# Value-weight product of a latent attention kernel: two 64x64 blocks in place of one 128x128 product

## The chip, the cores and the metric

The kernel runs on one core of one Trainium2 chip, as one launch. The metric is device time in microseconds (us), lower is better. The kernel before takes 921.04 us, the median of three runs (920.78 to 921.74).

## The reference, cut to what matters

One layer of a perceiver: 8 batches of 64 latent tokens (width 256) attend to a context of 1601 tokens per batch, then to themselves, then pass a gated feed-forward block.

```python
def _L0_xattn_ref(Q, K, V, WQ, WK, WV, WO, bO):      # K = V = ctx_1024 (8, 1601, 256)
    q = (Q @ WQ).reshape(N, ql, 16, 64)              # 16 heads of 64
    k = (K @ WK).reshape(N, kl, 16, 64)
    v = (V @ WV).reshape(N, kl, 16, 64)
    compat = jnp.einsum('nqhk,nlhk->nhql', q, k) / math.sqrt(64)
    weights = jax.nn.softmax(compat, axis=3)
    attn = jnp.einsum('nhqk,nkhv->nqhv', weights, v).reshape(N, ql, 16 * 64)
    return attn @ WO + bO

x = x + _L0_xattn_ref(_layernorm(x), ctx_1024, ctx_1024, ...)
x = x + _L0_attn_ref(_layernorm(x), ...)                        # self attention
x = x + _L0_ffn_ref(_layernorm(x), ...)                         # gated feed-forward
```

What the change touches is the last product of the cross attention, by head: (weights @ context) @ WV. The kernel never forms v for the whole context. It first takes the weighted sum of the raw context, 256 wide, and multiplies that by the head's own 64 columns of WV.

## The kernel before, in words

The cross attention runs as 64 steps, one for each of 8 batches and 8 tiles of two heads (`step(b, t, ...)`, L1089). The partition axis of a step holds 2 heads x 64 queries = 128 rows: head 0's queries in rows 0 to 63, head 1's in rows 64 to 127. The first and the last batch are written out, the six between them are one loop.

Within a step TensorE (PE) issues, in this order:

- four groups of transposes of this step's exponentials (`probs_transposes`, L1031), and between them the four chunks of the next step's scores (`scores_chunk`, L1046: six matmuls of 400 or 402 columns each, operands rounded to the float32r type). After the third group come two transposes of the finished output of the step before (`o_transposes`, L1054);
- `by_wv` for the step before (L1061): the value-weight product. Its stationary operand is a 128x128 block of WV (128 of the 256 input features by the two heads' 128 columns), its moving operand a 128x128 block of the transposed output oT (the same features by 2 x 64 queries), two matmuls accumulating in one PSUM bank, MISC, both float32;
- the weighted sum over the 13 blocks of the context (L1139 and L1141 for each block), with `q_by_wk` (L1037), which prepares the query of the step after next, in the midst of it, after the fifth block.

The product of `by_wv` is 128x128: two heads' value columns by two heads' queries. Only its two diagonal 64x64 blocks are heads with their own queries, and only these are read: `heads_low` on ScalarE (L484) copies partitions 0 to 63, columns 0 to 63; `heads_high` on VectorE (L745) copies partitions 64 to 127, columns 64 to 127.

The order on each engine is fixed by the program; engines meet through semaphores. `by_wv` waits for `ot_copied` (ScalarE has moved oT out of PSUM) and its last matmul raises `vp_filled`, for which the two copies wait; these raise `vp_low` and `vp_high`, for which `q_by_wk` waits, since it writes the same bank.

A float32 matmul of the program leaves two weight loads and two matmuls in the trace (the 128 matmuls of `by_wv` give 256 rows of each kind). A float32r matmul leaves one of each.

Later, in the self attention, two helpers use a part of the array: `self_scores` (L1263) has 64 stationary columns and writes partitions 0 to 63 for eight tiles, then 64 to 127 for eight; `self_heads` (L1277) has 64 contraction rows. Both are float32 with 128 moving columns. The products around them (`product`, L966) are float32r with the full array.

Of the kernel before, what the change touches and what calls it, by code (L numbers as in the profile page):

```python
# [12 lines left out]
P = 128  # L13
# [4 lines left out]
def perceiver_layer(nc, x, ctx, WQ, WK, WV, WO, bO, q_w, q_b, k_w, k_b, v_w, v_b, l_w, l_b,  # L18
# [11 lines left out]
    KD = D // P  # L30
    NT = HD // P
    DH = P // 2
# [29 lines left out]
    def sb(name, shape, dt=F32, at=None):  # L62
        n = 4
        for s in shape[1:]:
            n *= s
        n = (n + 31) // 32 * 32
        if at is None:
            at = place[0]
            place[0] += n
        return nc.alloc_sbuf_tensor_at(name, shape, dt, offset=at)  # L70
# [28 lines left out]
    WVs = sb("WVs", [P, KD, HD])  # L99
# [13 lines left out]
    oT = sb("oT", [P, KD, P])  # L113
# [44 lines left out]
    with ExitStack() as es:  # L158
        ps = es.enter_context(nc.psum_tensor("ps", [P, 8, 512], F32))
        SC, TP, ACC, MISC = 0, 4, 6, 7  # L160
# [800 lines left out]
        def _(pe):  # L961
# [95 lines left out]
            def by_wv(t, g):  # L1057

                pe.wait_ge(ot_copied, g + 1)
                for k in range(KD):  # L1060
                    ins = pe.matmul(ps[:, MISC, 0:P], WVs[:, k, t * P:(t + 1) * P], oT[:, k, :],  # L1061
                                    start=(k == 0), stop=(k == KD - 1))
                ins.then_inc(vp_filled, 1)

            for t in range(3):
# [23 lines left out]
            def step(b, t, first, last):  # L1089
# [32 lines left out]
                if before:  # L1122
                    by_wv(pt, g - 1)
# [70 lines left out]
            pe.wait_ge(ring_freed, t_base(NB - 1, NT - 1, True) + NG)  # L1194
            attention_weights(4)
            by_wv(NT - 1, G - 1)
            for n in range(5, 7):
                attention_weights(n)
# [185 lines left out]
```

## Time and profile before

| | |
|---|---|
| median of three runs | 921.04 us (920.78 to 921.74) |
| profiled execution, first to last instruction (span) | 918.6 us |
| what lies between the two | 2.4 us (the page gives the profiled execution no other time than its span) |
| PE matmul busy | 899.7 us, 98% |
| PE weight load busy | 842.7 us, 92% |
| VectorE / ScalarE / GpSimd busy | 57% / 48% / 14% |
| granted TensorE clock, mean | 0.998 of 2.4 GHz |

A row of groups names line, engine, operation, the tensors written and read, `rows*columns` of the array that the instruction uses, and the moving operand's shape, with a count, busy time and the mean of one in ns. A row of the timeline has the start in us from the span's start, the time from the first start to the last end, and how many instructions it merges. A matmul's end is modelled: its record is longer than the distance to the next one, since matmuls are pipelined. So what one matmul costs the stream is read from distances between starts: in a row that merges n of them, (length - length of one) / (n - 1). A matmul that comes first after a pause has a longer record than its neighbours, by the time in which it still waits for its weights; its effective start is the start plus that excess.

### The profile page before, as it was taken

What the parts mean: (1) busy time and instruction counts of PE and PEld (TensorE: products, weight loads), DVE (VectorE), ACT (ScalarE), POOL (GpSimd) and SP (SyncE); (2) the same over time, 40 slices, a digit from 0 to 9 for tenths busy, and PEclk for the clock granted to TensorE, in tenths of its full rate; (3) what the DMA queues carried; (4) which work ended last, traced back from release to release, by engine and by line L of the source; (5) the groups of instructions that cost most, each with busy time, mean ns of one, the idle gap of its engine ahead of it and who ended that gap; (6) DMA issues with size and microseconds to landing.
All of it is one profiled execution on the core that took longest, in us unless ns stands there. A gap on an engine that the chain in (4) does not pass through costs nothing.

```text
span 918.6 us, 16003 instructions
## 1 busy us (share of the span) xinstructions
PE 899.7 (98%) x5978; PEld 842.7 (92%) x5978; DVE 526.5 (57%) x1068; ACT 441.3 (48%) x999; POOL 126.3 (14%) x51
## 2 busy tenths in 40 slices
PE   6999999999999999999999999999999999999988
PEld 5899999999999999999999999999999998888988
DVE  7655555555555555565556555655555555778885
ACT  5544544444444544454445444544454444555552
POOL 6600030002100130004000400040000002380000
PEclk9999999999999999999999999999999999999999
DMA  7100020002000100010002000100004001130000
GB/s 243 74 1 1 1 72 1 1 1 73 0 0 0 71 0 0 0 71 0 0 0 71 0 0 0 39 32 0 0 0 138 1 1 47 58 116 1 2 1 24
DMA packets 14193, 26.17 MB, mean 28 GB/s; under 512 B 2760, under 2 KB 12240, under 8 KB 13136
## 3 DMA queue, kind: packets, MB, share of 16 engines
q1 hardware_dynamic: 11504, 25.18, 7.9%
q10 hardware_dynamic: 2656, 0.53, 0.3%
q8 instruction: 23, 0.38, 0.2%
q14 instruction: 10, 0.08, 0.0%
HBM read 25.18 MB, written 0.52 MB: 28 GB/s over the span
## 4 chain that ended last, share of the span: by engine, by line
PE 93%; DVE 5%; ACT 1%; issue 1%; DMA 0%; DVEq 0%
PE ps L1046 31%; PE ps L1139 21%; PE ps L1141 11%; PE ps L1031 10%; PE ps L966 7%; PE ps L1037 3%; PE ps L1061 3%; PE ps L1021 2%; PE ps L1054 2%; PE ps L1263 1%; PE ps L1341 1%; DVE heads L881 1%; PE ps L1277 1%; DVE xn L657 1%; DVE fp L813 1%
## 5 line engine op out<-in xcount | busy, mean ns | idle before, releaser
L1046 PE MATMUL ps<-ctxT,qp 128*128 128x400 f32 (+1 forms) x1536 | 334.0, 358 | 0.2
L1139 PE MATMUL ps<-ctxs,probsT 128*128 (+2 forms) x832 | 309.5, 409 | 0.0
L1046 PEld LDWEIGHTS ps<-ctxT,qp 128*128 128x128 f32 x1536 | 264.2, 189 | 4.8 <-DVE ctxT L699 1.9
L1141 PE MATMUL ps<-ctxs,probsT 128*128 (+2 forms) x832 | 231.9, 279 | 0.0
L706 DVE TENSOR_TENSOR probsT<-ps,probsT 128x512 fp32r<-128x512 f32 (+1 forms) x256 | 150.2, 588 | 126.6 <-ACT probsT L456 125.5
L1139 PEld LDWEIGHTS ps<-ctxs,probsT 128*128 128x128 f32 (+1 forms) x832 | 156.6, 188 | 29.3
L456 ACT ACTIVATE probsT<-ps 128x512 fp32r<-128x512 f32 (+1 forms) x256 | 132.0, 516 | 86.9 <-PE ps L1031 86.1
L1141 PEld LDWEIGHTS ps<-ctxs,probsT 128*128 128x128 f32 (+1 forms) x832 | 157.3, 189 | 0.0
L1031 PE MATMUL ps<-ident,probs 128*128 128x128 f32 (+1 forms) x832 | 132.8, 273 | 2.2 <-issue 1.2
L1031 PEld LDWEIGHTS ps<-ident,probs 128*128 128x128 f32 (+1 forms) x832 | 102.1, 140 | 11.9 <-issue 1.8
L466 ACT ACTIVATE probs<-ps,negmax 128x1200 f32<-128x1200 f32 x64 | 80.8, 1262 | 61.1 <-DVE negmax L727 61.1
L351 POOL CAST ctxs<-raw 128x3072 f32 (+3 forms) x16 | 25.2, 1575 | 516.7 <-PE ps L1141 501.4
L720 DVE TENSOR_REDUCE rowmax<-ps 128x1 f32<-128x1200 f32 x64 | 89.5, 1398 | 2.2 <-PE ps L1046 2.2
L732 DVE TENSOR_TENSOR rowsum<-expsum 128x1 f32<-128x1 f32 x64 | 15.7, 246 | 112.7 <-ACT probs L468 112.6
L740 DVE SCALAR_TENSOR_TENSOR o_sb<-ps,rinv,o_lo 128x256 f32<-128x256 f32 x64 | 31.0, 484 | 78.9 <-ACT o_lo L475 78.9
L475 ACT ACTIVATE o_lo<-ps,rinv 128x256 f32<-128x256 f32 x64 | 30.4, 475 | 80.3 <-PE ps L1141 79.5
L356 POOL TENSOR_TENSOR ctxs<-raw,ctxs 128x3072 f32 (+3 forms) x16 | 60.3, 3772 | 2.5 <-POOL ctxs L351 1.1
L480 ACT ACTIVATE oT<-ps 128x256 f32<-128x256 f32 x64 | 24.7, 386 | 64.5 <-PE ps L1054 64.5
L699 DVE TENSOR_TENSOR ctxT<-ps,ctxT 128x512 fp32r<-128x512 f32 (+1 forms) x64 | 35.7, 572 | 26.5 <-ACT ctxT L450 26.2
L484 ACT ACTIVATE headsT<-ps 64x64 f32 (+1 forms) x64 | 13.9, 217 | 73.4 <-PE ps L1061 73.4
L450 ACT ACTIVATE ctxT<-ps 128x512 fp32r<-128x512 f32 (+1 forms) x64 | 32.1, 506 | 31.1 <-PE ps L1021 30.3
L1061 PE MATMUL ps<-oT,WVs 128*128 128x128 f32 x256 | 38.9, 274 | 0.4 <-ACT oT L480 0.4
(101 smaller groups left out, 936.4 us busy)
## 6 DMA issues: line engine op xcount, KB each, us to landing
raw<-in_ctx_dram SPq DMA_DIRECT2D x8, 1536.0 KB
WKs<-in_L_xattn_WK_dram SPq DMA_DIRECT2D x4, 256.0 KB, 5.1
WQs<-in_L_xattn_WQ_dram SPq DMA_DIRECT2D x4, 256.0 KB, 6.1
WVs<-in_L_xattn_WV_dram SPq DMA_DIRECT2D x1, 1024.0 KB, 11.9
nat<-in_L_attn_q_w_dram SPq DMA_DIRECT2D x1, 1024.0 KB, 5.4
nat<-in_L_attn_k_w_dram SPq DMA_DIRECT2D x1, 1024.0 KB, 8.0
nat<-in_L_attn_v_w_dram SPq DMA_DIRECT2D x1, 1024.0 KB, 10.3
WOs<-in_L_xattn_WO_dram SPq DMA_DIRECT2D x1, 1024.0 KB, 5.1
```

Source lines behind the costliest of these rows:

```text
L356: pool.tensor_tensor(ctxs[0:rows, b % 2, j0:j1, 1, :], raw[0:rows, j0:j1, :], ctxs[0:rows, b % 2, j0:j1, 0, :].bitcast(F32), ALU.subtract) ...
L456: act.activation(probsT[0:rows, 0, j0:j1, :].rearrange("p j n -> p (j n)"), ps[0:rows, ring_bank(i), 0:(j1 - j0) * P], ACT.Copy).then_inc( ...
L466: act.activation(probs[:, par, 0:CL].rearrange("p (c n) -> p c n", c=NC - 1), ps[:, SC:SC + NC - 1, 0:CW], ACT.Exp, bias=negmax[:, par:par ...
L699: dve.tensor_tensor(ctxT[:, 1, :, j0 * P:j0 * P + w], src, ctxT[:, 0, :, j0 * P:j0 * P + w].bitcast(F32), ALU.subtract).then_inc(ring_free ...
L706: dve.tensor_tensor(probsT[0:rows, 1, j0:j1, :].rearrange("p j n -> p (j n)"), ps[0:rows, ring_bank(i), 0:(j1 - j0) * P], probsT[0:rows, 0 ...
L720: dve.tensor_reduce(rowmax[:, par, 0:1], ps[:, SC:SC + NC - 1, 0:CW], AX.XY, ALU.max)
L966: ins = pe.matmul(out, left(a, k), right(c, k), start=(k == 0 and a + c == 0), stop=(k == n - 1 and a == 1))
L1031: ins = pe.transpose(ps[0:r, ring_bank(i), c:c + P], probs[:, t % 2, j * P:j * P + r], ident[:])
L1046: ins = pe.matmul(ps[:, SC + n, 0:w], qp[:, a, k, :], ctxT[:, c, k, n * CW:n * CW + w], start=(r == 0), stop=(r == len(order) - 1))
L1061: ins = pe.matmul(ps[:, MISC, 0:P], WVs[:, k, t * P:(t + 1) * P], oT[:, k, :], start=(k == 0), stop=(k == KD - 1))
L1139: pe.matmul(ps[:, ACC, :], probsT[0:r, 0, j, :], ctxs[0:r, b % 2, j, :, :].rearrange("p a d -> p (a d)"), start=(j == 0), stop=False)
L1141: ins = pe.matmul(ps[:, ACC, 0:D], probsT[0:r, 1, j, :], ctxs[0:r, b % 2, j, 0, :], start=False, stop=(j == NJ - 1))
```

## The change

Each of the two matmuls of `by_wv` (one for each half k of the 256 features) becomes two: for lo = 0 and lo = 64 the stationary operand is the 64 columns of WV of one head, the moving operand the 64 queries of the same head, and the output the 64x64 block at partitions and columns lo to lo + 63 of the same bank. The two other blocks of the bank, which nobody reads, are no longer computed. The order is k = 0 low, k = 0 high, k = 1 low, k = 1 high. The last of the four raises `vp_filled`. No other instruction is changed, and none moves: the four stand where the two stood on PE.

```diff
                 pe.wait_ge(ot_copied, g + 1)
                 for k in range(KD):
-                    ins = pe.matmul(ps[:, MISC, 0:P], WVs[:, k, t * P:(t + 1) * P], oT[:, k, :],
-                                    start=(k == 0), stop=(k == KD - 1))
+                    for lo in (0, DH):
+                        ins = pe.matmul(ps[lo:lo + DH, MISC, lo:lo + DH], WVs[:, k, t * P + lo:t * P + lo + DH],
+                                        oT[:, k, lo:lo + DH], start=(k == 0), stop=(k == KD - 1))
                 ins.then_inc(vp_filled, 1)
```

Here P is 128, DH 64 and KD 2.

## Rows read from the trace of the kernel before

**Rows 1.** The page: PE's busy time, then the chain that ended last.

```profile
PE 899.7 (98%) x5978; PEld 842.7 (92%) x5978; DVE 526.5 (57%) x1068; ACT 441.3 (48%) x999; POOL 126.3 (14%) x51
...
PE 93%; DVE 5%; ACT 1%; issue 1%; DMA 0%; DVEq 0%
```

**Rows 2.** One batch: window, length, each engine's busy us (instructions), clock, DMA.

```profile
215.00:309.00 94.00, 94.00 (x606) 88.21 (x607) 50.27 (x103) 44.53 (x103) 10.69 (x4) 1.00 0.05 18
```

**Rows 3.** Waits of PE: line and releaser, total us, times, longest.

```profile
PE ps L1031 <- DVE probsT L706: 1.0, 1, 1.0
...
PE ps L1061 <- ACT oT L480: 0.4, 1, 0.4
```

**Rows 4.** Groups by line and form: the value-weight product.

```profile
L1061 PE MATMUL ps<-oT,WVs 128*128 128x128 f32 x256 | 38.9, 274 | 0.4 <-ACT oT L480 0.4
```

**Rows 5.** Timeline of PE and its weight loads around one value-weight product.

```profile
463.77 0.34 PE L1046 MATMUL ps<-ctxT,qp 128*128 128x402 f32 x1
463.95 0.60 PE L1061 MATMUL ps<-oT,WVs 128*128 128x128 f32 x4
464.28 0.19 PEld L1139 LDWEIGHTS ps<-ctxs,probsT 128*128 128x128 f32 x1
464.31 0.48 PE L1139 MATMUL ps<-ctxs,probsT 128*128 x1
...
464.74 0.40 PE L1139 MATMUL ps<-ctxs,probsT 128*128 x1
```

**Rows 6.** Timeline: from the whole array to 64 columns, twice to L1263.

```profile
824.25 0.52 PE L966 MATMUL ps<-xnT,wp 128*128 128x256 f32 x3
824.62 0.28 PE L966 MATMUL ps<-xnT,wp 128*128 128x256 f32 x1
824.82 0.19 PEld L1263 LDWEIGHTS ps<-q,kT 128*64 128x64 f32 x2
824.84 0.31 PE L1263 MATMUL ps<-q,kT 128*64 128x128 f32 x1
...
859.68 0.27 PE L1277 MATMUL ps<-att,v 64*128 64x128 f32 x1
859.88 0.13 PEld L1263 LDWEIGHTS ps<-q,kT 128*64 128x64 f32 x1
...
859.88 0.32 PE L1263 MATMUL ps<-q,kT 128*64 128x128 f32 x1
```

**Rows 7.** Timeline: from 64 columns back to the whole array, twice.

```profile
830.61 0.27 PE L1263 MATMUL ps<-q,kT 128*64 128x128 f32 x1
830.81 0.30 PEld L966 LDWEIGHTS ps<-wp,xnT 128*128 128x128 f32 x2 [0.17 <-issue]
...
865.67 0.27 PE L1263 MATMUL ps<-q,kT 128*64 128x128 f32 x1
865.87 0.39 PE L966 MATMUL ps<-wp,heads 128*128 128x256 f32 x1
```

**Rows 8.** Timeline of L1263: around a change of half, and after it.

```profile
826.18 0.66 PE L1263 MATMUL ps<-q,kT 128*64 128x128 f32 x8
...
826.57 1.15 PE L1263 MATMUL ps<-q,kT 128*64 128x128 f32 x9
```

**Rows 9.** Timeline: float32 transposes of 65 moving columns, in two batches.

```profile
498.20 0.22 PE L1021 MATMUL ps<-ident,raw 65*128 65x65 f32 x1
...
498.26 0.23 PE L1021 MATMUL ps<-ident,raw 65*128 65x65 f32 x1
...
592.97 0.28 PE L1021 MATMUL ps<-ident,raw 65*128 65x65 f32 x2
```

**Rows 10.** Timeline: the two copies behind the product, and the next user of the bank.

```profile
464.68 0.22 ACT L484 ACTIVATE headsT<-ps 64x64 f32 x1 [1.35 <-PE ps L1061]
...
464.99 0.23 DVE L745 COPY headsT<-ps 64x64 f32 x1
...
466.02 0.30 PEld L1037 LDWEIGHTS ps<-qbd,WKT 128*128 128x128 f32 x2
```

## The prediction

> **What bounds the kernel now.** I read the page first. PE is busy for 98% of the span, and 93% of the chain that ended last is PE's own work [rows 1]. Busy time alone proves little, since matmul ends are modelled, so the next view is one batch of the cross attention by engine: in a stretch of 94.00 us PE is busy for 94.00, VectorE for 50, ScalarE for 45 [rows 2]. Then the list of what PE waited for: in the whole cross attention no wait recurs by step. The value-weight product itself waited 0.4 us, once, and the one wait for the transposes' ring was 1.0 us [rows 3]. So a nanosecond added to PE's stream in a step is a nanosecond of the span, and one taken out is gained.
>
> The product has 256 rows of matmuls, 64 products of 4 [rows 4]. In the timeline of one of them the reader should see a stream without a seam [rows 5]: the four stand (0.60 - 0.27)/3 = 0.11 us apart, and the weights of the next line are loading at 464.28, as the fourth matmul starts (463.95 + 3 x 0.11). From the start of the last scores matmul (463.77) to the effective start of the first weighted sum (464.31, plus 0.48 - 0.40, the excess of its record over the second one's, is 464.39) pass 0.62 us: 0.18 for that scores matmul, 4 x 0.11 for the product. The product costs 0.44 us a step, 28 us in 64 steps.
>
> **The change part by part.** Four loads and matmuls of the trace (two per float32 matmul) become eight, with 64 stationary and 64 moving columns each. Three terms follow.
>
> *Inside the product.* A float32 matmul of 128 moving columns follows the one before by 0.11 us [rows 5], one of 65 columns by 0.06 [rows 9]. So 0.06 us for 64 columns is an estimate from these two. Whether eight of them take 8 x 0.06 depends on whether the two halves of the array run side by side. The self attention's scores use 64 columns, first the low half, then the high half. Within a half the matmuls stand (1.15 - 0.27)/8 = 0.11 us apart; around a change of half, eight of them stand (0.66 - 0.27)/7 = 0.056 apart [rows 8]. That is two streams at 0.11 each, interleaved: the high half starts some three matmuls before the low half is through. So halves do overlap, and a change of half costs nothing. In the new product the half changes after every two rows, so I take two streams of four at 0.06, the second one slot behind: from the first to the last start 4 x 0.056 = 0.22 us. The lower end is both streams together, 3 x 0.056 = 0.17; the upper end is no overlap, 7 x 0.06 = 0.42.
>
> *Going in.* Before the product and after it PE works with the whole array. The trace has such a change. From a 256-column matmul at 824.62, whose kind stand (0.52 - 0.28)/2 = 0.12 apart, the first 64-column matmul starts effectively at 824.84 + (0.31 - 0.27) = 824.88, which is 0.26 later: 0.14 too late. Its weight load starts only at 824.82, 0.20 after the last matmul's start, while in a seamless stream it starts with it. The second case, from 64 rows to 64 columns, gives 859.88 + 0.05 - 859.68 = 0.25 against 0.11: again 0.14 [rows 6]. So the product's first matmul comes 0.18 + 0.14 = 0.32 after the last scores matmul.
>
> *Going out.* From the last 64-column matmul at 865.67 the next full one starts effectively at 865.87 + (0.39 - 0.28) = 865.98, 0.31 later instead of 0.11, so 0.20 too late. The other case shows the same pause before the weight load, 830.81 - 830.61 = 0.20 [rows 7]. These ended on a 128-column matmul; ours ends on 64 columns, so 0.06 + 0.20 = 0.26, and 0.31 as upper end if the pause counts from the start. The waits that the program has at these places don't explain the pause: the product's neighbour L1139 stands behind waits too, and its weights load without one [rows 5].
>
> The first page to weigh is the Trainium skill's "TensorEngine Tiling (Array Packing)". Its section on theoretical speedup promises up to twice the rate where the stationary side is 64 wide or less. By that alone the product would fall from 0.44 to 0.22 us. The section on key properties of the same page says "Changing tiling mode (not just tile) drains the TensorE", without a price; rows 6 and 7 agree and give the price.
>
> *The sum.* A step goes from 0.62 to 0.32 + 0.22 + 0.26 = 0.80 us, +0.18. In 62 steps PE is the bound throughout; of the last two products one follows a wait and one stands among the weight transposes, and I count neither. 62 x 0.18 = 11 us. Against the profiled execution: 918.6 + 11 = 929.6 us of span; the median of the runs lies 2.4 us above the span, so 932 us. The same with the lower ends, 0.32 + 0.17 + 0.26 = 0.75: +8 us, 929.
>
> *What else the change touches.* Half the multiplications of the product go, but a matmul's time goes with its moving columns, so that is contained above. The copies behind the product end at 465.22, and the next user of the bank loads weights at 466.02 [rows 10]. They wait for the last of the eight, and the pause of the way out lies behind that, so their cover of 0.8 us grows a little. If it were gone, q_by_wk would wait on PE, at full price. Nothing moves on ScalarE, VectorE or the DMA queues, and both vector engines get slack.
>
> **The rivals.**
>
> *A: the halves run one after the other.* Both write one PSUM bank, MISC, whereas the scores' two halves met in different banks; no row shows two halves in one bank. Then 0.32 + 0.42 + 0.26 = 1.00, +0.38 a step, 62 x 0.38 = 24 us: 945. Against it: different partitions, and the overlap of rows 8.
>
> *B: a load is not hidden behind the matmul of its own half,* so that load (0.05) and matmul (0.06) follow each other, 0.11 a row: 0.32 + 7 x 0.11 + 0.31 = 1.40, +0.78, 62 x 0.78 = 48 us: 969. For it speaks only that at 859.88 the load and the effective start of its matmul are 0.05 apart [rows 6]. Against it: the weights for L1139 load as L1061 still runs [rows 5], and eight rows in 0.66 us [rows 8] leave no room for it. A fourth loss, a pause at each change of half, would land near here too, and rows 8 speak against it.
> The skill's "TensorE: Matmul & The Clock Gate", in the section on packing small matmuls, has a rule by which B would come about: weight loads overlap matmuls in flight only when the row group differs, and our halves share all rows. The loads in rows 5 contradict it as a general rule.
>
> *C, the other side: the change of mode costs nothing here,* because the pauses of rows 6 and 7 belong to their places and not to the mode. With none, and with halves side by side, 0.18 + 0.22 + 0.11 (the next full weight load) = 0.51 against 0.62: 62 x -0.11 = -7 us, 914. It decides if the two pauses together stay under that 0.11 us. With none and the halves in turn, 0.18 + 0.42 + 0.11 = 0.71, +6 us, 927. Against it: four changes in rows 6 and 7, four times 0.20 us between the last matmul's start and the next instruction. The doubling that the first page promises, in full, would be 62 x -0.22 = -14 us, 907; the trace has no place where it came without the pauses.
>
> *D: nothing to be seen,* because the product was hidden or gains and pauses cancel. The first is against rows 2 and 3; the second needs pauses of 0.11 us in all, where rows 6 and 7 come to 0.14 + 0.15 (0.26 - 0.11).
>
> **How the numbers follow.** The forecast (929 to 936, with halves partly overlapped up to 940) has 0.62, A 0.20, B with its kin 0.07, C in full 0.05, C with the halves in turn 0.03, D 0.03. A measurement of this kernel can tell about 0.2%, some 1.8 us, from no change. Faster by more: 0.05 of C and a little of D, 0.06. Within: 0.03. Slower: 0.91. The range leaves out B and the fast end of C and takes in A with its longer way out (0.32 + 0.42 + 0.31 = 1.05, +27, 948): 926 to 948. The point is the likeliest, 932.
>
> **What the new profile would show.** The product's line with 512 matmul rows in place of 256, of form 128*64. Before each first one of them a weight load some 0.26 us after the start of the last scores matmul; after the last a pause of about 0.1 to 0.15 us before L1140 (the old L1139) loads. From first to last start 0.22 (forecast), 0.42 (A) or 0.77 (B). A batch, now 592.97 - 498.20 = 94.77 us from one transposed tail block to the next [rows 9], would be 8 x 0.18 = 1.4 us longer. The prediction is wrong if weight loads run into the product without a pause (C), or if the eight rows stand 0.06 or more apart.

## The result, and the profile after

The changed kernel takes 931.15 us, the median of four runs (929.54 to 931.70), against 920.98 before (four runs too): a ratio of 1.0106, 95% interval 1.0093 to 1.0119. It is slower by 10.2 us, as forecast (932).

The page of the kernel after, the lines that answer to [rows 1], shows that PE still fills the span and the chain.

```profile
span 927.3 us, 16515 instructions
...
PE 908.1 (98%) x6234; PEld 830.9 (90%) x6234; DVE 526.0 (57%) x1068; ACT 440.9 (48%) x999; POOL 126.2 (14%) x51
...
PE 92%; DVE 5%; ACT 1%; issue 1%; DMA 0%; ACTq 0%; DVEq 0%
```

One batch, from one transposed tail block to the next, answers to [rows 2, 9]. The columns are those of rows 2, and the two lines of the timeline bound another batch.

```profile
216.23:312.23 96.00, 95.97 (x644) 87.39 (x643) 50.73 (x104) 45.15 (x104) 10.68 (x4) 1.00 0.05 17
```

```profile
504.21 0.28 PE L1021 MATMUL ps<-ident,raw 65*128 65x65 f32 x2
...
600.21 0.28 PE L1021 MATMUL ps<-ident,raw 65*128 65x65 f32 x2
```

A batch takes 96.00 us instead of 94.77: +1.23, or 0.154 a step. Over 64 steps that is 9.8 us, and the first scores of the self attention do start 10.0 us later, at 834.83 where they started at 824.84 [rows 6]. The medians differ by 10.2.

```profile
834.83 6.05 PE L1264 MATMUL ps<-q,kT 128*64 128x128 f32 x64
```

The profiled spans differ by less, 927.3 - 918.6 = 8.7. The rest of the kernel is the same program in both. Its matmuls come 10.0 us later in the kernel after until 884.98 (894.98 there), and 8.7 us later from 893.87 (902.57) on. Between the two, the granted clock fell in the profiled execution of before: behind a stretch in which PE was busy for 1.71 of 4.00 us, two windows have a mean of 0.72 and 0.86, so a part of them ran at 1.2 GHz in place of 2.4 (columns as in rows 2, the clock is the third figure from the end). The execution after has no such fall; its mean clock over the span is 1.000.

```profile
880.00:884.00 4.00, 1.71 (x15) 1.47 (x13) 3.79 (x11) 3.39 (x9) 0.00 (x0) 1.00 0.00 0
884.00:888.00 4.00, 3.84 (x23) 3.85 (x24) 1.89 (x6) 0.20 (x1) 0.00 (x0) 0.72 0.00 0
888.00:892.00 4.00, 4.00 (x31) 4.00 (x31) 2.35 (x9) 1.96 (x4) 0.00 (x0) 0.86 0.00 0
```

Now the product itself. The timeline of the kernel after, around one of them, answers to [rows 5]; the line numbers behind the product are one higher than before. The rows x2, x6 and x1 are the first two, the last six and the last one of the x8.

```profile
469.31 0.34 PE L1046 MATMUL ps<-ctxT,qp 128*128 128x402 f32 x1
...
469.58 0.31 PEld L1062 LDWEIGHTS ps<-oT,WVs 128*64 128x64 f32 x8 [0.26 <-issue]
469.58 0.45 PE L1062 MATMUL ps<-oT,WVs 128*64 128x64 f32 x8
...
469.58 0.28 PE L1062 MATMUL ps<-oT,WVs 128*64 128x64 f32 x2
...
469.69 0.34 PE L1062 MATMUL ps<-oT,WVs 128*64 128x64 f32 x6
...
469.81 0.22 PE L1062 MATMUL ps<-oT,WVs 128*64 128x64 f32 x1
...
469.96 0.19 PEld L1140 LDWEIGHTS ps<-ctxs,probsT 128*128 128x128 f32 x1
469.97 0.50 PE L1140 MATMUL ps<-ctxs,probsT 128*128 x1
...
470.42 0.40 PE L1140 MATMUL ps<-ctxs,probsT 128*128 x1
```

The loads of the product wait until 469.58, 0.27 us after the start of the last scores matmul, with the weight loader idle for 0.26. The first matmul's record is 0.27 long (the longest of the group below) where a settled one takes 0.22, so it starts effectively at 469.63. The first two records together fill 0.28, so the second starts within 0.01 us of the first: the low half and the high half of a pair start together. The last of the eight starts at 469.81, 0.18 later. The starts of the last six lie within 0.34 - 0.22 = 0.12 us: three such pairs, 0.058 apart. The next full weight load comes at 469.96, 0.15 after the last matmul's start, and the weighted sum starts effectively at 469.97 + 0.50 - 0.40 = 470.07. From 469.31 to 470.07 are 0.76 us where before there were 0.62 [rows 5]. In all the steps the loader sits idle ahead of L1062 for 15.4 us in 63 places, with no engine named as the cause:

```profile
L1062 PEld LDWEIGHTS ps<-oT,WVs x512: 132/138/138, 50.7 to 797.2; 128*64 128x64 f32 x171
L1062 PE MATMUL ps<-oT,WVs x512: 222/222/271, 50.7 to 797.2; 128*64 128x64 f32 x171
...
  issue: 15.4, 63
```

### The profile page after: what moved, and what is told of

It is laid out like the page before. It is cut to its first block, busy times and chain, and to the rows that moved or that the text cites. A ratio compares the mean times of both kernels' runs of the same rounds, so it can differ in the third digit from the quotient of the medians.

```text
span 927.3 us, 16515 instructions
## 1 busy us (share of the span) xinstructions
PE 908.1 (98%) x6234; PEld 830.9 (90%) x6234; DVE 526.0 (57%) x1068; ACT 440.9 (48%) x999; POOL 126.2 (14%) x51
## 4 chain that ended last, share of the span: by engine, by line
PE 92%; DVE 5%; ACT 1%; issue 1%; DMA 0%; ACTq 0%; DVEq 0%
PE ps L1046 30%; PE ps L1140 22%; PE ps L1142 11%; PE ps L1031 10%; PE ps L966 6%; PE ps L1037 3%; PE ps L1062 3%; PE ps L1021 2%; PE ps L1054 2%; PE ps L1264 1%; PE ps L1342 1%; DVE heads L881 1%; PE ps L1278 1%; DVE xn L657 1%; DVE fp L813 1%
## 5 line engine op out<-in xcount | busy, mean ns | idle before, releaser
L1046 PE MATMUL ps<-ctxT,qp 128*128 128x400 f32 (+1 forms) x1536 | 333.6, 358 | 0.2
L1140 PE MATMUL ps<-ctxs,probsT 128*128 (+2 forms) x832 | 313.9, 414 | 0.0
L1046 PEld LDWEIGHTS ps<-ctxT,qp 128*128 128x128 f32 x1536 | 263.8, 189 | 4.9 <-DVE ctxT L699 1.9
L1142 PE MATMUL ps<-ctxs,probsT 128*128 (+2 forms) x832 | 233.6, 281 | 0.0
L1140 PEld LDWEIGHTS ps<-ctxs,probsT 128*128 128x128 f32 (+1 forms) x832 | 156.5, 188 | 34.8
L1031 PE MATMUL ps<-ident,probs 128*128 128x128 f32 (+1 forms) x832 | 132.5, 272 | 2.3 <-issue 1.3
L1031 PEld LDWEIGHTS ps<-ident,probs 128*128 128x128 f32 (+1 forms) x832 | 102.6, 140 | 10.9 <-issue 1.9
L1037 PE MATMUL ps<-qbd,WKT 128*128 (+1 forms) x256 | 38.7, 273 | 0.0
```

The costliest lines, as they stand in the source:

```text
L1031: ins = pe.transpose(ps[0:r, ring_bank(i), c:c + P], probs[:, t % 2, j * P:j * P + r], ident[:])
L1037: ins = pe.matmul(ps[:, MISC, k * P:(k + 1) * P], WKT[:, t, k * P:(k + 1) * P], qbd[:, t, b, :], start=True, stop=True)
L1046: ins = pe.matmul(ps[:, SC + n, 0:w], qp[:, a, k, :], ctxT[:, c, k, n * CW:n * CW + w], start=(r == 0), stop=(r == len(order) - 1))
L1140: pe.matmul(ps[:, ACC, :], probsT[0:r, 0, j, :], ctxs[0:r, b % 2, j, :, :].rearrange("p a d -> p (a d)"), start=(j == 0), stop=False)
L1142: ins = pe.matmul(ps[:, ACC, 0:D], probsT[0:r, 1, j, :], ctxs[0:r, b % 2, j, 0, :], start=False, stop=(j == NJ - 1))
```

## The experiments

The theory to be tested: the time lies in two pauses, one at each change between the whole array and the half arrays, paid per change and not per row; inside, the halves run side by side. The rivals: it is the rows that cost (eight for four); the halves don't overlap; the pauses belong to the place of the product or to its waits.

### One half alone

```diff
-                    for lo in (0, DH):
+                    for lo in (0,):
```

> The changed kernel without the high block: only the even heads' 64x64 product is computed, the odd heads' result is left out. Four loads and matmuls a step instead of eight, and the same two changes of mode. Theory (the time is two pauses of about 0.14 us at the change of mode, and the two halves run side by side, 7 ns apart): a step goes from 0.319 + 0.182 + 0.253 = 0.754 us to 0.319 + 3 x 0.058 + 0.253 = 0.746, so 64 x -0.008 = -0.5 us, 930 to 931.5. Rival (each added row costs its own slot, 0.03 to 0.06 us): 4 rows less are 0.12 to 0.24 us a step, 916 to 923.

Measured: 930.71 us, ratio to before 1.0095 (1.0078 to 1.0112). Half of the product's work is gone (the odd heads' result is left out), and the time is that of the changed kernel within the noise. The timeline of one product:

```profile
457.16 0.34 PE L1046 MATMUL ps<-ctxT,qp 128*128 128x402 f32 x1
457.43 0.45 PE L1062 MATMUL ps<-oT,WVs 128*64 128x64 f32 x4
457.80 0.50 PE L1140 MATMUL ps<-ctxs,probsT 128*128 x1
```

Four rows take the 0.45 us that eight took, and the pauses stand at the same places. The second half is free; what costs is the visit.

### Half by half

```diff
-                for k in range(KD):
-                    for lo in (0, DH):
+                for lo in (0, DH):
+                    for k in range(KD):
```

> The changed kernel with the order low k=0, low k=1, high k=0, high k=1: four rows of one half, then four of the other. Theory (halves overlap as far as the queue looks ahead, three to four rows, as in the scores of the self attention): the four of the high half start 0.06 to 0.18 us after the low ones, the product takes 0.19 to 0.36 in place of 0.18, 931 to 942. Rival (halves overlap freely whatever the order): 931. Rival (they overlap only where neighbours alternate): 7 x 0.058 = 0.41, +0.23 a step, 946.

Measured: 931.68 us, ratio 1.0102 (1.0085 to 1.0118). The time lies at the foot of the theory's range (931 to 942) and on the first rival's 931, so the rows have to decide. Its eight rows are through in 0.46 us, as against 0.45. This is the first rival, and not my theory's delay of 0.06 to 0.18 us:

```profile
460.22 0.46 PE L1062 MATMUL ps<-oT,WVs 128*64 128x64 f32 x8
```

So four rows of one half ahead don't hold up the first row of the other.

### The same number of rows on the whole array

```diff
-                for k in range(KD):
-                    ins = pe.matmul(ps[:, MISC, 0:P], WVs[:, k, t * P:(t + 1) * P], oT[:, k, :],
-                                    start=(k == 0), stop=(k == KD - 1))
+                for lo in (0, DH):
+                    for k in range(KD):
+                        ins = pe.matmul(ps[:, MISC, lo:lo + DH], WVs[:, k, t * P:(t + 1) * P],
+                                        oT[:, k, lo:lo + DH], start=(k == 0), stop=(k == KD - 1))
```

> The kernel before with the same number of rows as the changed one but no change of mode: 128 stationary columns, the 128 moving columns cut into two matmuls of 64 each, low then high; everything is computed as before. Theory (the pauses belong to the change of mode; with the whole array a row takes as long as the load of 128 columns, 0.107): no pause before or after the product, 8 rows at 0.11, 0.88 us instead of 0.44, 64 x 0.44 = 28 us, 949. Rival (a row's time is its moving columns): 8 x 0.06, 921 to 923. Rival (the pauses come from the number of rows or from the waits there): pauses here too, 0.28 a step more than either of the two.

Measured: 946.77 us, ratio 1.0272 (1.0255 to 1.0289), close to the theory's 949. The rows show no pause on either side. The product starts at 455.42, which is 0.18 after the last of the three scores matmuls (454.88 + 2 x 0.18), and the weights of L1140 load at 456.20, as the last of the eight rows of the product is running.

```profile
454.88 0.70 PE L1046 MATMUL ps<-ctxT,qp 128*128 128x402 f32 x3
455.42 1.00 PE L1062 MATMUL ps<-oT,WVs 128*128 128x64 f32 x8
```

```profile
456.20 0.19 PEld L1140 LDWEIGHTS ps<-ctxs,probsT 128*128 128x128 f32 x1
```

Eight rows with the same waits at the same place leave no gap, so neither the rows nor the place make the pauses. It shows too what the half arrays are worth: with 128 stationary columns a row takes 0.11 us even if only 64 columns move (the second of the eight follows the first after 0.06, the others follow after 0.11).

### Two visits instead of one

The high block moves behind the first pair of the weighted sum; all eight rows are still computed. The diff is cut to the place of the second visit.

```diff
                     ins = pe.matmul(ps[:, ACC, 0:D], probsT[0:r, 1, j, :], ctxs[0:r, b % 2, j, 0, :],
                                     start=False, stop=(j == NJ - 1))
+                    if j == 0 and before:
+                        by_wv_high(pt)
```

> The changed kernel with its product cut in two: the low block (k = 0, 1) where the product was, the high block one weighted-sum pair later. The same eight loads and matmuls, twice as many changes of mode. Theory (pauses per change): the first visit 0.319 + 3 x 0.058 + 0.253 = 0.75 as with the low block alone, the second adds 0.14 + 0.17 + 0.25 = 0.57 us a step, 64 x 0.57 = 36 us: 967. Rival (no price for a change, only the overlap of the halves is lost): 4 x 0.058 = 0.23 a step more, 946. Rival (the time is that of the rows): 931.

Measured: 965.16 us, ratio 1.0469 (1.0445 to 1.0493). That is 34 us above the changed kernel where the theory said 36, and far from the rivals. The second visit (L1069) looks like the first:

```profile
453.47 0.45 PE L1062 MATMUL ps<-oT,WVs 128*64 128x64 f32 x4
453.84 0.50 PE L1147 MATMUL ps<-ctxs,probsT 128*128 x1
454.18 0.28 PE L1149 MATMUL ps<-ctxs,probsT 128*128 x1
454.39 0.45 PE L1069 MATMUL ps<-oT,WVs 128*64 128x64 f32 x4
454.76 0.50 PE L1147 MATMUL ps<-ctxs,probsT 128*128 x1
```

### Four steps in one visit

If the price is per visit, the products of several steps in one visit should share it. The transposed outputs of four steps get their own places, and the bank takes four products at 64 columns each. The diff is cut to the product.

```diff
             def by_wv(t, g):
+                if (t + 1) % GN:
+                    return
                 pe.wait_ge(ot_copied, g + 1)
-                for k in range(KD):
-                    for lo in (0, DH):
-                        ins = pe.matmul(ps[lo:lo + DH, MISC, lo:lo + DH], ...)
+                for s in range(GN):
+                    n = t + 1 - GN + s
+                    for k in range(KD):
+                        for lo in (0, DH):
+                            ins = pe.matmul(ps[lo:lo + DH, MISC, s * DH:(s + 1) * DH],
+                                            WVs[:, k, n * P + lo:n * P + lo + DH],
+                                            oT_slot(s)[:, k, lo:lo + DH], start=(k == 0), stop=(k == KD - 1))
                 ins.then_inc(vp_filled, 1)
```

> The changed kernel's product, but done for four steps at once: the transposed outputs of four steps are kept, and every fourth step computes the four products of two 64x64 blocks in one visit to the half arrays, 16 visits instead of 64; the copies take four tiles at once. Theory (pauses per visit): a visit takes 0.319 + 15 x 0.058 + 0.007 + 0.253 = 1.45 us where the kernel before takes 0.18 + 16 x 0.11 = 1.94 for four products: 16 x -0.49 = -8 us against the kernel before, 913. Rival (the pauses come per product, from its waits or its place): 64 of them stay, 931. Rival (the time is that of the rows): 931.

Measured: 917.39 us, ratio 0.9946 (0.9929 to 0.9962): faster than the kernel before by half a per cent, and 4 us short of the theory's 913. The visit itself is as forecast (461.54, the start of the last scores matmul, to 462.99 is 1.45; the row below merges the last three scores matmuls, 0.18 apart):

```profile
461.18 0.70 PE L1068 MATMUL ps<-ctxT,qp 128*128 128x402 f32 x3
461.81 0.45 PE L1088 MATMUL ps<-oT,WVs 128*64 128x64 f32 x8
462.09 0.87 PE L1088 MATMUL ps<-oT_more,WVs 128*64 128x64 f32 x24
462.89 0.50 PE L1167 MATMUL ps<-ctxs,probsT 128*128 x1
...
463.34 0.40 PE L1167 MATMUL ps<-ctxs,probsT 128*128 x1
```

The rest is in the waits of the weight loader (line, releaser, total us, times, longest): in the steps that have no product now, what stood behind it comes too early. In seven batches the next context's transposes (L1043) wait for the ring, and in six the weighted sum (L1167) for its first group.

```profile
PEld ps L1043 <- DVE probsT L724: 3.0, 7, 0.4
...
PEld ps L1167 <- DVE probsT L724: 2.0, 6, 0.3
```

### Four steps in one go, without the halves

The same grouping with four full products of the kernel before (`ps[:, MISC, s * P:(s + 1) * P]`).

> The grouping of four steps without the halves: four full 128x128 products of the kernel before in one go every fourth step. No change of mode, 16 x 0.11 us as before. Theory (the gain of the grouping by four is that of the half arrays): no gain here, and the two waits that the grouping exposed show too, 0.33 us at the step that takes the next batch's first transposes and 0.37 at the last step of a batch, 7 times each, +5 us: 926. Rival (the gain comes from grouping itself, fewer copies and waits): 917 as with the halves.

Measured: 924.00 us, ratio 1.0028 (1.0018 to 1.0038). It lies above the kernel before, by somewhat less than forecast, and not at 917: grouping alone costs the uncovered waits (3.0 us in seven places and 2.1 in six, as with the halves), so the 0.8% between this and the grouping with halves (1.0028 and 0.9946, some 7 us) are the half arrays'.

### Eight steps in one visit: where to put it

The visit stands at the last step of a batch (`t = 7`, with the products of steps 7, 0, ..., 6).

> The halves for eight steps at once, once a batch, at the last step of the batch, where the grouping by four left a wait of 0.37 us uncovered. Theory: a visit takes 0.319 + 31 x 0.058 + 0.007 + 0.253 = 2.38 us where the kernel before takes 0.18 + 32 x 0.11 = 3.70 for eight products: 8 x -1.32 = -10.6 us; the wait at the step before (the second transposes of the next batch's context, 0.33 us, 7 times) stays uncovered, +2.3: 913. If the pauses were per product: 931.

Measured: 916.15 us, ratio 0.9949 (0.9930 to 0.9968), 3 us above the theory. A wait that I had not expected costs 4.1 us: transposes of the exponentials (L1062 of this kernel, L1031 of the one before) wait for the query that VectorE finishes at L739. It is not quite new, since the kernel before has it for 1.3 us in all.

```profile
PEld ps L1031 <- DVE qp L713: 1.3, 6, 0.2
```

```profile
PEld ps L1062 <- DVE qp L739: 4.1, 6, 0.7
PEld ps L1052 <- DVE probsT L732: 3.0, 7, 0.4
```

The timeline around one of the six waits shows what the query stands behind:

```profile
500.41 0.89 DVE L774 COPY headsT<-ps 64x64 f32 x2 [0.83 <-PE ps L1097]
...
509.80 6.83 POOL L376 TENSOR_TENSOR ctxs<-raw,ctxs 128x3072 f32 x1 [0.18 <-POOL ctxs L371]
...
515.51 1.13 DVE L758 TENSOR_TENSOR rowsum<-expsum 128x1 f32<-128x1 f32 x1 [2.00 <-ACT probs L488]
...
517.26 0.42 PEld L1062 LDWEIGHTS ps<-ident,probs 128*128 128x128 f32 x4 [0.67 <-DVE qp L739]
```

The copies of the visit (L774) are long through. Ahead of the query VectorE has a row sum that takes 0.16 us in 57 of the 64 steps. Here it takes 1.13 and ends at 516.64, as GpSimd's work on the next context ends (509.80 + 6.83 = 516.63). All seven long ones of this kernel end within 0.03 us of that work, and so do the seven of the kernel before, where six of them take 0.72 to 0.76 us. That VectorE is held until GpSimd is through is read from these ends; no run changed GpSimd's work. PE then comes to the transposes behind the first step of a batch 0.44 us sooner than in the kernel before, since that step has no product now: the wait of 0.21 there would become 0.65, and it is 0.67.

Next, the first two transposes of the coming context two pairs later (the diff is cut to the line that says where):

```diff
-    CT_AT = (0, 1, 5, 8, 11)
+    CT_AT = (2, 3, 5, 8, 11)
```

> As the grouping by eight, and the first two transposes of the next batch's context stand after the second and third pair of the weighted sum instead of before the first and second, so that the ring's third and fourth slot are free when they come. Theory: the wait of 0.33 us in 7 batches is gone too: 2.3 us less than without this, 911. Rival (the later transposes delay the exponentials that stand behind them on ScalarE, or the ring): no gain, 913 or more.

Measured: 914.50 us, ratio 0.9929 (0.9904 to 0.9954). The wait of 3.0 us shrinks to 1.4 (L1052, now for L725), and the median falls by 1.65, though the two intervals overlap. The wait for the query stays, 4.0 us.

```profile
PEld ps L1062 <- DVE qp L739: 4.0, 6, 0.7
...
PEld ps L1052 <- DVE ctxT L725: 1.4, 7, 0.2
```

Then the visit at the first step of the next batch (`t = 0`, the products of steps 0 to 7), with the later transposes kept:

> The halves for eight steps at once, taken at the first step of the next batch instead of the last step of the batch, with the next batch's first two context transposes after the second and third pair of the weighted sum. At the last step the visit of 2.4 us stood ahead of the copies and exponentials on ScalarE, and the next step then waited up to 0.7 us for the query (7 times); the first step has slack there. Theory: that wait goes, -4 us; the wait of 0.37 us at the last step of a batch, which the visit had covered, comes back, +2.6: 913. Rival (the visit delays the same chain at any step): 914.5 + 2.6 = 917.

Measured: 912.37 us, ratio 0.9909 (0.9892 to 0.9926). The wait for the query is gone and the one of the last step is back, as the theory had it:

```profile
PEld ps L1168 <- DVE probsT L725: 2.0, 6, 0.3
```

The reason is another than the theory's. The visit of 2 us now stands in the first step of a batch, ahead of its weighted sum. In the trace the row sum there starts at 512.67, after GpSimd's work has ended at 504.77 + 6.79 = 511.56, and takes 0.16 us. So the visit covers the wait for the query, as at the last step it covered the other: 4.0 us against 2.0. The medians differ by 2.1 us, though the two intervals overlap.

This is the fastest version measured, by 8.6 us against before and about 19 against the changed kernel. Last, an attempt at that wait: VectorE finishes the first group of transposed exponentials ahead of the maximum.

```diff
+                    t_lo(b, t, 0, last)
                     max_first(g + 1, par)
-                    t_lo(b, t, 0, last)
```

> The same, and in the last step of a batch VectorE finishes the first group of transposed exponentials before the first maximum of the next scores, so that the weighted sum of that step finds its first group ready. Theory: the wait of 0.37 us goes 7 times, -2.6 us against the same kernel without this: 910.5. Rival (the maximum and the exponentials behind it come 0.7 us later and the next step waits for them): 913 or more.

Measured: 914.02 us, ratio 0.9927 (0.9909 to 0.9944), so no gain. The wait moved: the first group is ready, but the maximum pushes back the second, for which the fifth pair of the weighted sum waits 0.69 us.

```profile
498.69 0.19 PEld L1168 LDWEIGHTS ps<-ctxs,probsT 128*128 128x128 f32 x1 [0.69 <-DVE probsT L725]
```

## Why the prediction was right

- **PE bounds the cross attention, so a step's nanoseconds are the span's.** Right: 0.154 us a step by the batch, 9.8 us in 64 steps, 10.0 at the start of the self attention, 10.2 in the medians. The list of waits in the prediction is PE's own. The weight loader has two that recur once a batch in the kernel before, 1.9 us in seven places for the transposed context (the scores, L1046) and 1.3 us in six for the query (L1031); they are short against the sum.
- **Going in, 0.32 us.** Right: 469.63 - 469.31 = 0.32, with the weight load held back until 469.58. The price read from the self attention's two places held in a third.
- **Going out, 0.26 us.** Right: 470.07 - 469.81 = 0.26, and the pause runs from the end of the moving columns, as I took it, not from the start. One visit a step, two, one in four steps and one in eight fit these two terms, and the whole array with the same rows shows neither. The price is 0.14 us going in and 0.15 going out, against a stream without a change. The Trainium skill's "TensorEngine Tiling (Array Packing)" says, in its section on key properties, that changing the tiling mode drains TensorE; the trace agrees, with these pauses.
- **Inside, 0.22 us.** The kind was right, the size a little large: 0.18, near my lower end of 0.17. I had the second half start a slot behind; it starts together with the first (the half alone needs the same 0.45 us of the timeline). With this a step would be 0.76 instead of my 0.80, and 62 steps 8.7 us. That "a matmul's time goes with its moving columns" does not hold with 128 stationary columns, where 64 moving ones take 0.11 us as 128 do; with 64 stationary ones they take 0.058.
- **What made up for it** was not in the sum. The pairs of matmuls of the weighted sum run at one of two paces. In the kernel before, 50 of the 64 weighted sums run at 0.347 or 0.348 us a pair, and 14, those of the last two steps of seven batches, at 0.353 or 0.354. In the kernel after, 63 of the 64 run at the slower pace. Summed over the weighted sums of six batches, by the distances between the ends of successive matmuls, it is 4.00 us a step against 3.96: +0.045, some 3 us in all. Of a step's 0.154 the product and its pauses make 0.76 - 0.62 = 0.14, so about 0.03 came back in other places. Nearly half of that is the wait for the query, which the kernel after doesn't have: its first step of a batch is longer, and the transposes behind it gain 0.1 us a batch. The rest stays open. The forecast of 932 owes part of its nearness to two misses of opposite sign.
- **Rival A** (halves in turn) and **B** (0.11 a row) fell with the 0.18 us: both halves use all 128 rows, and their loads and matmuls overlap. That both write one bank did no harm. By the rule of the Trainium skill's "TensorE: Matmul & The Clock Gate", in the section on packing small matmuls, weight loads overlap matmuls in flight only where the row group differs, which would have brought about B; the 0.18 us speaks against it as a general rule.
- **Rival C** (no price here) fell with the idle loader. Yet its full doubling, -14 us, is what the larger groups approach: eight steps a visit give -8.6. **D** fell with the result.

The pairs of the weighted sum in the kernel before, in a usual step (five pairs of 0.348 us) and in the last step of a batch (five of 0.354); the lines between are the other pairs:

```profile
466.92 0.40 PE L1139 MATMUL ps<-ctxs,probsT 128*128 x1
...
468.66 0.39 PE L1139 MATMUL ps<-ctxs,probsT 128*128 x1
...
504.37 0.39 PE L1139 MATMUL ps<-ctxs,probsT 128*128 x1
...
506.14 0.40 PE L1139 MATMUL ps<-ctxs,probsT 128*128 x1
```

In the kernel after, in a usual step (five of 0.354):

```profile
472.62 0.40 PE L1140 MATMUL ps<-ctxs,probsT 128*128 x1
...
474.39 0.40 PE L1140 MATMUL ps<-ctxs,probsT 128*128 x1
```

What sets the pace stays open. The kernel with the same rows on the whole array has the slower pace in the same 14 weighted sums as the kernel before, so the number of instructions doesn't decide. A visit alone doesn't either: the kernel before has the slower pace without one, and behind seven of the eight visits of the grouping by eight at the last step the pairs run at the faster one (five of 0.348, in the batch whose visit starts at 498.13):

```profile
503.33 0.40 PE L1176 MATMUL ps<-ctxs,probsT 128*128 x1
...
505.07 0.39 PE L1176 MATMUL ps<-ctxs,probsT 128*128 x1
```

## What to carry to other kernels

Before a product is cut to half arrays, set the two pauses of the visit (0.29 us together here) against what the visit saves: this product was 0.44 us long, and without the pauses its halves would have needed 0.18 + 0.11 = 0.29 up to the next full weight load, which saves 0.15. So once a step it lost, and once in eight steps it won. Gather the work of several steps until the visit is long against its pauses. Where it then stands, it covers one wait and uncovers others: compare what each place covers (2.0 us at the last step of a batch, 4.0 at the first). A price read from another place of the same trace, with the same change of form, held to 0.01 us here.

## What the runs showed of the hardware

- The two halves start 0.007 us apart, and 0.013 apart if four rows of one half are issued ahead of the other's first: half the product takes as long as the whole (930.71 against 931.15 us).
- With 128 stationary columns a float32 row costs 0.11 us whether 128 or 64 columns move (0.60 us for four, 1.00 us for eight); with 64 of each it costs 0.058, and two of them run at a time.
- The pairs of float32r matmuls of the weighted sum run at 0.347 or at 0.353 us, and stay at one pace for many pairs: 14 of 64 weighted sums at the slower one in the kernel before, 63 of 64 in the kernel after. I had expected nothing there, and can't explain it.
- A 128x1 addition on VectorE that takes 0.16 us took 0.72 to 2.27 in seven of the 64 steps of the kernel before, and each time ended within 0.03 us of the end of a GpSimd operation that ran beside it.
